# ScalarE weighs two of the seven tiles of an edge slot

**Trace summary.** How to read it: one execution, slowest core, us unless ns; L and a number is a source line. 1 busy time by engine, 2 the same in 40 slices (tenths; PEclk the granted TensorE clock), 3 DMA queues, 4 the chain that set the end, 5 groups by cost and what they waited for, 6 DMA issues and landing times. The chain is left out here.

```text
span 4037.5 us, 42018 instructions
## 1 busy us (share of the span) xinstructions
PE 2426.9 (60%) x10306; PEld 1550.5 (38%) x10306; DVE 2612.5 (65%) x4219; ACT 1306.9 (32%) x3195; POOL 2039.9 (51%) x1698
## 2 busy tenths in 40 slices
PE   3331322067477887877777772667766119999822
PEld 2221100023134444444444441445445108888611
DVE  7774895268799999999999973677775300010166
ACT  1110000055555565666555540222222002222200
POOL 0002748312278777777777753666662451111254
PEclk8765555578789999999999996777777559999855
DMA  1115401433466666666666663133320436666543
GB/s 60 56 57 148 186 0 27 156 116 135 139 187 196 186 198 194 193 192 191 189 187 197 196 157 89 50 81 95 71 69 31 135 133 202 205 218 204 175 141 117
DMA packets 444044, 561.01 MB, mean 139 GB/s; under 512 B 152095, under 2 KB 382668, under 8 KB 433104
## 3 DMA queue, kind: packets, MB, share of 16 engines
q0 software_dynamic: 69840, 229.37, 20.3%
q1 hardware_dynamic: 240433, 196.00, 16.1%
q10 hardware_dynamic: 133696, 134.92, 10.1%
HBM read 328.50 MB, written 231.64 MB: 139 GB/s over the span
## 5 line engine op out<-in xcount | busy, mean ns | idle before, releaser
L1192 POOL DMA_INDIRECT run_pay<-table,run_ids x798 | 972.8, 1219 | 248.6 <-issue 226.4
L1270 PE MATMUL run_ep<-run_pay,run_mask 128*128 128x260 f32 x1568 | 442.0, 399 | 48.2 <-ACTq L1377 48.2
L1527 DVE TENSOR_TENSOR_SCAN run_hh<-run_da,run_dbx 128x898 f32<-128x898 f32 x224 | 452.4, 2019 | 0.0
L1260 PE MATMUL run_ys<-run_hc,k_ident 128*128 128x448 f32 x896 | 411.0, 588 | 1.8 <-DVE run_hc L1484 1.8
L2299 DVE COPY exp_xT<-exp_tr 128x512 f32<-128x512 f32 x64 | 44.3, 692 | 567.9 <-PE exp_tr L2231 564.2
L1376 ACT ACTIVATE run_ob<-run_ep 128x260 f32<-128x260 f32 x784 | 300.0, 383 | 307.9 <-PE run_ep L1270 264.4
L1270 PEld LDWEIGHTS run_ep<-run_pay,run_mask 128*128 128x128 f32 x1568 | 278.7, 191 | 212.9 <-issue 137.2
L1352 ACT ACTIVATE run_da<-run_dt,run_a_neg 128x448 f32 (+1 forms) x450 | 273.1, 654 | 0.0
L1476 DVE TENSOR_TENSOR run_pay<-run_pay,run_wp 128x1792 f32<-128x1792 f32 x112 | 225.6, 2014 | 51.6 <-ACT run_pay L1358 51.6
L1484 DVE TENSOR_TENSOR run_hc<-run_hh,run_cc 128x896 f32<-128x896 f32 x224 | 242.6, 1083 | 18.3 <-PE run_cc L1233 4.0
L1506 DVE TENSOR_TENSOR run_dbx<-run_u,run_bb 128x896 f32<-128x896 f32 x224 | 240.0, 1071 | 4.5 <-issue 2.1
(11 more groups left out here) (333 smaller groups left out, 4822.8 us busy)
## 6 DMA issues: line engine op xcount, KB each, us to landing
agg_d<-run_ob ACTq DMA_DIRECT2D x112, 910.0 KB, 4.9
disp_d<-ord_zero SPq DMA_DIRECT2D x16, 1024.0 KB, 29.2
exp_xt<-disp_d SPq DMA_DIRECT2D x64, 256.0 KB, 6.1
eout_d<-exp_yo ACTq DMA_DIRECT2D x64, 256.0 KB, 2.1
dtu_d<-min_dtu SPq DMA_DIRECT2D x15, 896.0 KB, 3.5
run_pay<-table,run_ids POOLq DMA_INDIRECT x798
szq_d<-min_szq SPq DMA_DIRECT2D x14, 896.0 KB, 4.4
run_szq<-szq_d SPq DMA_DIRECT2D x14, 896.0 KB, 5.9
```

The source lines that it names most:

```text
L1192: pool.indirect_dma_start(pay[:, g % RING, k, :], None, A["table"], bass.IndirectOffsetOnAxis(ids[:, g % GPC, k:k + 1], 0)).then_inc(gat[g ...
L1260: mm = pe.matmul(ys[:, h, 0:TC], K.ident[:, :], hc[:, n % KEPT, h, :], start=(n == 0), stop=(n == NS - 1))
L1270: pe.matmul(ep[:, k % EB, 0:ROW], mask[:, g % 2, k, :], pay[:, g % RING, k, :], start=True, stop=True).then_inc(ep_r, 1)
L1527: ch.mark(dve.tensor_tensor_scan(hh[:, q, :, :].rearrange("p a t -> p (a t)"), da[:, q, :, :].rearrange("p a t -> p (a t)"), dbx[:, q, :, ...
```

**Starting point.**

| | before |
|---|---|
| median of 3 runs | 4038.41 us (4037.62 to 4041.61) |
| the profiled execution's own time | 4039.25 us |
| its span in the profile | 4037.5 us |
| VectorE busy | 2612.5 us (65%) |
| TensorE busy | 2426.9 us (60%) |
| GpSimd busy | 2039.9 us (51%) |
| ScalarE busy | 1306.9 us (32%) |
| from 1440 to 1660 us, inside the stage: VectorE, TensorE, GpSimd, ScalarE busy | 202.97, 176.71, 171.66, 133.21 of 220 us |

**Reference program.**

```python
proj = (x @ gat_w.T).reshape(n, NH, FOUT)
e = jax.nn.leaky_relu(s_src[src] + s_tgt[tgt], 0.2)
exp_e = jnp.exp(e - jnp.max(e))
denom = jax.ops.segment_sum(exp_e, tgt, num_segments=n)
attn = exp_e / (denom[tgt] + 1e-16)
agg = jax.ops.segment_sum(proj[src] * attn[:, :, None], tgt, num_segments=n)
...
def step(h, t):
    dA_t, dBx_t, C_t = t
    h = dA_t * h + dBx_t
    return (h, h @ C_t)
_, y = lax.scan(step, jnp.zeros((xc.shape[1], D_STATE), xs.dtype), (dA, dBx, Cm))
```

**Modification.** ScalarE multiplies tiles 5 and 6 of each slot, head by head, by activations that copy with a scale per row; VectorE's multiply covers tiles 0 to 4. The exponentials of a slot are issued ahead of its first mask. TensorE waits for all eight activations before it sums tile 5.

```diff
@@ -1077,6 +1077,7 @@
     EB = 2
     LEFT, RIGHT = range(0, 4), range(4, GRP)
     FIRST, MIDDLE, LAST = range(0, 2), range(2, 5), range(5, GRP)
+    DONE = LAST[0]
     with ExitStack() as ctx:
         ph = Phase(nc, "run", ctx)
         idx = ph.sb("idx", [P, ET + IDS * GRP], I32)
@@ -1124,7 +1125,7 @@
         ob_w = ph.sems("ob_w0 ob_w1")
         bb_r, bb_f, cc_r, da_r, da_f, hc_r, hc_f, ys_r, yT_r, yp_r, yo_w = ph.sems(
             "bb_r bb_f cc_r da_r da_f hc_r hc_f ys_r yT_r yp_r yo_w")
-        em_r, dch, ach, pch = ph.sems("em_r dch ach pch")
+        em_r, pa_r, dch, ach, pch = ph.sems("em_r pa_r dch ach pch")
         block = ph.block()
 
         def chunks(eng, body, turn):
@@ -1263,6 +1264,8 @@
             def sum_tiles(g, tiles):
                 if 0 in tiles:
                     c.wait(pm_r)
+                if LAST[0] in tiles:
+                    c.wait(pa_r, 2 * HEADS)
                 for k in tiles:
                     if k in (LEFT[0], RIGHT[0]):
                         c.wait(mask_r)
@@ -1355,7 +1358,14 @@
             def weights(g):
                 c.wait(d_r)
                 act.activation(wp[:, g % 2, :, :], arg[:, g % 2, :, :], ACT.Exp).then_inc(w_r, 1)
-                act.activation(pay[:, g % RING, :, D:ROW], arg[:, g % 2, :, :], ACT.Exp).then_inc(w_r, 1)
+                ch.mark(act.activation(pay[:, g % RING, :, D:ROW], arg[:, g % 2, :, :], ACT.Exp))
+                return ch.n
+
+            def weigh(g, k):
+
+                for h in range(HEADS):
+                    part = pay[:, g % RING, k, h * FOUT:(h + 1) * FOUT]
+                    act.activation(part, part, ACT.Copy, scale=pay[:, g % RING, k, D + h:D + h + 1]).then_inc(pa_r, 1)
 
             def masks(g, tiles):
 
@@ -1402,15 +1412,18 @@
                         prepare(i + 1, 0, last)
                     late = (g - 1) % GPC if g or not first else None
                     if n % 2 == 0:
+                        weighted = weights(g)
                         masks(g, LEFT)
-                        weights(g)
                         if late is not None:
                             leave(t0 + (g - 1) * GRP, late, MIDDLE)
+                        ch.after(weighted)
+                        weigh(g, LAST[0])
                     else:
                         if late is not None:
                             leave(t0 + (g - 1) * GRP, late, LAST)
                         masks(g, RIGHT)
                         leave(t0 + g * GRP, g, FIRST)
+                        weigh(g, LAST[1])
                     if n in (4, 6) and not first:
                         leave_rows(i - 1, n // 2 - 2)
 
@@ -1470,10 +1483,10 @@
                 dve.tensor_tensor(arg[:, g % 2, :, :], z[:, g, :, :], tc[:, g % 2, :, HEADS:2 * HEADS], ALU.subtract).then_inc(d_r, 1)
 
             def weigh(g):
-                c.wait(w_r, 2)
+                c.wait(w_r)
                 dve.sem_inc(tc_f, 1)
-                heads = pay[:, g % RING, :, 0:D].rearrange("p t (h f) -> p t h f", h=HEADS)
-                dve.tensor_tensor(heads, heads, wp[:, g % 2, :, :].unsqueeze(3).to_broadcast([P, GRP, HEADS, FOUT]),
+                heads = pay[:, g % RING, 0:DONE, 0:D].rearrange("p t (h f) -> p t h f", h=HEADS)
+                dve.tensor_tensor(heads, heads, wp[:, g % 2, 0:DONE, :].unsqueeze(3).to_broadcast([P, DONE, HEADS, FOUT]),
                                   ALU.mult).then_inc(pm_r, 1)
 
             def read(n, first):
```

**After the run.** Slower: a run takes 1.7% more time than it did.

| | before | after |
|---|---|---|
| median | 4038.1 us (4037.62 to 4041.61, 4 runs) | 4107.06 us (4101.02 to 4115.14, 4 runs) |
| ratio, with its 95% interval | | 1.0171 (1.0151 to 1.0191) |
| span of the profiled execution | 4037.5 us | 4099.3 us |

The changed kernel is 1.7% slower, 69 us. One line of its page shows the busy time of each engine.

The account below looks back on a forecast made before the run. VectorE and a nearly full GpSimd were taken to hold the edge and scan stage: 65 + 50 = 115 us off VectorE, capped near 48 us by gathers, estimated at 25 us, giving 4013 us, range 3982 to 4048.

Parts of the forecast that it names:

- the strongest way to a slower kernel: ScalarE's in-order queue: it becomes the pacing engine, a slot grows 0.2 us, 22 us in all, about 4060 us; slower: 0.21.
- the one on ScalarE: ScalarE's queue: eight more activations a slot, estimated at 0.2 to 0.25 us each, 1.6 to 2 us a slot.
- VectorE's relief: VectorE's weighing multiply: two sevenths of it taken off, 0.58 us a slot, 65 us over 112 slots.
- most of it would turn into waits for gathers: GpSimd nearly as full as VectorE: most of the 115 us becomes VectorE waiting for gathers.
- the 25 us forecast: Whole change: estimated gain, below the bound of about 48 us, less where scans fall on gathers.
- a bound of 48 us: GpSimd in the edge and scan stage: it waits only 48.0 us for a free ring buffer, capping the gain.
- The new order: Exponentials ahead of a mask: should remove most of VectorE's 0.56 us wait a slot, 50 us over 112 slots.
- The scan and the gather: GpSimd gathers: one begun just after a scan starts takes 2.72 us against 0.95 free, ending about 0.75 us after it.
- The price of one activation: ScalarE's 64-column weighing activation: 0.2 to 0.25 us each, estimated from the 28-column one at 209 ns.

**Why the prediction was wrong.**

**The main cause.** The eight weighing activations hold ScalarE's in-order queue for 1.95 us a slot (a slot is seven tiles of edges and two states of the scan), and ScalarE becomes the engine that sets the pace: the exponentials that VectorE's multiply waits for stand in the same queue. With the new order and eight such activations on data that nobody needs, and with VectorE's multiply whole, the kernel took 4124.46 us, against 4019.57 us with the new order and no such activation: 105 us for the activations alone. The forecast named this course as the strongest way to a slower kernel, with 4060 us and a chance of 0.21, and held 4013 us for likeliest; 4107.06 us was measured, outside its range.

**The step that failed** is the one on ScalarE: 1.6 to 2 us more a slot in its queue was left out of the sum, and so taken for free. The size of the load was nearly right: the engine's busy time grew by 210 us over 112 slots, 1.9 us a slot. What it costs was not, and it costs in two ways.

The first is the room in the queue, slot by slot. In an ordinary slot ScalarE's chain was 8.81 us, of 10.31, so it had 1.5 us to give, and the changed slot takes 10.76 us. Behind the start of a chunk (eight slots, one pass of the loop) it had none: ScalarE stands 6.2 us for TensorE in slot 1 of the kernel before, and in slots 2 and 3 it also waits for and copies output rows, and VectorE waits for its exponentials there even before the change, 1.84 and 1.15 us in front of the multiplies of two such slots, 0.81 us in the slot behind them, and nothing in the one after that. One tile's weighing, 0.97 us, put in slots 2, 3 and 4 of each chunk gave 4048.55 us; put in slots 5, 6 and 7 it gave 4013.02 us, no slower than the 4019.57 us without any weighing on ScalarE.

The second the forecast didn't have at all: a stall of ScalarE where the loop goes back to its start. It is in the three kernels that add 32 or 64 activations to a chunk: with one tile of each slot weighed by ScalarE 51.2 us over 12 turns, in the changed kernel 43.7 us, and with the activations on data that nobody needs 54.2 us. It is in none of the five that add none or 12, the kernel before among them. In those three one or two packets of the instruction queue start inside every stall, and 53 or 54 run between 1300 and 2330 us; in the other five none does. In the changed kernel VectorE waits 30.7 us for the exponentials right behind these stalls. Nothing was run to take the stall away and keep the load, so how the 69 us divide between queue and stall stays open, and so does whether it is the loading of instructions that makes the stall.

Against the kernel before, slot 0 of a chunk, the one with the stall, grew by 1.85 us, slots 2, 3 and 4 by 0.7 to 1.0 us each, slots 5 and 6 by 0.4 and 0.5 us and slot 7 by 0.2 us, and slot 1 became 0.5 us shorter: in all 4.85 us a chunk, which would be 68 us over 14.

**How a late ScalarE reaches VectorE.** The forecast's slower course had evictions and decays come late and a slot grow by 0.2 us; it grew by 0.6 us. The scans stood 0.0 us for decays. VectorE waited 140.0 us for the exponentials, against 51.6 before. TensorE waited 233 us for evictions, against 48, and with it VectorE waited longer for the input rows that TensorE makes (20.5 us against 1.9). The four waits of VectorE that grew most grew by 122 us; less 52 us of work that it lost, that is 70 us, where the stage grew by 66 us in the profiled executions.

**VectorE's relief** was forecast at 0.58 us a slot and measured at 0.53 (2015 to 1487 ns), 59 us in all. The forecast that most of it would turn into waits for gathers was right: with the new order and five tiles on VectorE, and tiles 5 and 6 weighed by nobody, the kernel took 4016.77 us, 3 us less than with seven tiles (12 us less between the two profiled executions). VectorE's wait for gathered rows grew by 47.5 us. So the change had about 21 us to win, near the 25 us forecast. That nearness is in part luck: the 25 us had no term of its own, only a bound of 48 us (GpSimd's waits for a free buffer were 58 us, as 10 us stood at another line), and 18.5 of the 21 us came from the order. ScalarE's time was paid for relief that was worth almost nothing.

**The new order** (exponentials ahead of the mask, and VectorE waiting for one of the two only) was forecast to remove most of a 0.56 us wait a slot, 50 us in all. Alone it was worth 18.5 us; the wait for the exponentials fell from 51.6 to 32.5 us. The gain sits in one slot of each chunk, slot 2, from 12.73 to 11.17 us; the other seven kept their length.

**The scan and the gather.** In the kernel before, each of the 201 gathers that start inside a scan ends 0.74 to 0.79 us after it, and the 174 that start ahead of a scan and run on into it take 0.94 to 0.97 us. With the new order and five tiles on VectorE, one that started at 1554.38 us, in a scan from 1554.10 to 1556.12, took 2.50 us, where a free one takes 0.95. Beside the multiply, whose weights lie in PSUM, they take 0.95 us too. The Trainium skill, "SBUF — State Buffer", section "Who interferes with whom", says that a VectorE instruction with two SBUF inputs contends with a GpSimd instruction that reads SBUF, and that one with at most one SBUF input, outside its two-port modes, doesn't. The traces agree: the scan has both inputs in SBUF, and the multiply has one in PSUM.

**The price of one activation.** It took 336 ns for 64 columns, and four in a row held the queue 0.97 us. The 28-column activation without a scale from memory took 209 ns, and the forecast took its price for the new ones from there. The Trainium skill, "ScalarE: Activation LUTs", section "What ACT_TABLE_LOAD costs", gives 186 ns plus 0.833 ns a column for an activation, about 93 ns more for each operand read by pointer, and an overlap of about 93 ns back to back. By it an estimate is 186 + 53 + 93 = 332 ns, and 4 x 239 = 0.96 us for a burst; the trace agrees with both. It would have sharpened the load to 1.9 us a slot; what that load costs still hangs on the room in ScalarE's chain, slot by slot, and on the turn of the loop.

What also stays open is why the second tile costs less than the first (58 us, then 29 us more). The stall is there with the first tile already (51.2 us of ScalarE's time, and 43.7 us with both), but the kernels differ also in relief and in how many slots are short of room; no run separates these.

**What to carry to other kernels.**

An engine that is busy a third of the kernel's time can still have no room in a stage: take one period of its queue, strike out the waits that stay whatever the others do (round trips, DMA issues), and compare what is left with the period, for each kind of slot and not for the mean. Before relieving the busiest engine, ask what stands right behind it: here the gathers did, and 59 us of relief was worth 3 us. Work that must move to a second engine goes into the slots where that engine is ahead; the same load cost 29 us in three slots of a chunk and nothing in three others. After adding instructions to a loop's body, look at the engine's idle time at the turn: here it stood up to 3.9 us there with 64 activations more in the body, and not with 12.

**What was not expected of the hardware.**

At the start of a chunk TensorE stood idle for 3.37 us in the kernel before, up to 1582.72 us, and its granted clock fell: 1.00 from 1560 to 1580 us, 0.54 from 1584 to 1590 us. These are the windows (busy us and count of PE, PEld, DVE, ACT and POOL; granted clock; DMA share; GB/s).

```profile
...
1560.00:1580.00 20.00, 13.64 (x57) 7.43 (x55) 17.86 (x17) 11.36 (x31) 16.04 (x14) 1.00 0.71 206
...
1584.00:1590.00 6.00, 6.00 (x10) 2.91 (x11) 6.00 (x6) 0.34 (x2) 4.78 (x5) 0.54 0.35 93
1590.00:1610.00 20.00, 18.14 (x77) 10.98 (x76) 17.48 (x18) 13.19 (x37) 12.63 (x11) 1.00 0.66 207
```

Eight state sums took 5.76 us there, where four take 1.67 us elsewhere. The level is about half, the 1.2 GHz of the two, and it comes just when ScalarE waits for the tile sums behind it; the same eight took 5.86 us in one chunk of the changed kernel and 4.75 us in the next, so it doesn't explain the difference between the two. That it is why ScalarE starts each chunk late is argued here, not shown by a run.
